# Token normalisation of the side batches in two attention stages: rows written by ScalarE instead of VectorE

### What does this kernel compute?

```python
def _layernorm(x, axis=-1, eps=1e-05):
    m = jnp.mean(x, axis=axis, keepdims=True)
    v = jnp.var(x, axis=axis, keepdims=True)
    return (x - m) / jnp.sqrt(v + eps)
...
h = h + _L2_attn_ref(_layernorm(h, axis=-1), ...)
h = h + _L2_ffn_ref(_layernorm(h, axis=-1), ...)
h = h + _L3_attn_ref(_layernorm(h, axis=-1), ...)
h = h + _L3_ffn_ref(_layernorm(h, axis=-1), ...)
```

### What was edited?

In A2 and A3 phase 1 is shared out anew. VectorE waits for `rstd` as before, but makes only the bias, minus mean times `rstd`, for six tiles in one instruction of 128x6. ScalarE then writes the six tiles of `xn` with `rstd` as scale and that as bias. VectorE waits at each phase 0 until all rows of the normalisations before are written, as the statistics reuse the same small buffers. ScalarE does its part at its own place for side jobs: in A2 ahead of the exponentials of the step after, behind the projection copies; in A3 behind the exponential of the step. The other stages keep the old way.

```diff
+ACT_NORMS = ("A2", "A3")
...
+        mrstd = sb("mrstd", [P, NT])
...
+        scale_ready = sem("scale_ready")
...
         @block.scalar
         def _(act):
-            max_n = [0]
+            max_n, scale_n = [0], [0]
+
+            def norm_result(b):
+
+                scale_n[0] += 1
+                act.wait_ge(scale_ready, scale_n[0])
+                for t in range(NT):
+                    ins = act.activation(xn[:, b * NT + t, :], h[:, b * NT + t, :], ACT.Identity,
+                                         scale=rstd[:, t:t + 1], bias=mrstd[:, t:t + 1])
+                    if t % 3 == 2:
+                        ins.then_inc(xn_ready, 1)
...
             def side_turns(stage, b, s):
                 for phase, what, q in side_jobs(stage, b, s):
+                    if phase == 1 and stage in ACT_NORMS:
+                        norm_result(q)
                     if phase == 2:
                         norm_turn(what, q)
...
+                        if stage in ACT_NORMS:
+                            dve.wait_ge(xn_ready, 2 * norm_count(what, q) - 2)
                         norm_stats(q)
-                    if phase == 1:
+                    if phase == 1 and stage in ACT_NORMS:
+                        rsqrt_var()
+                        dve.scalar_tensor_tensor(out=mrstd[:, :], in0=mv[:, :, 0], scalar=-1.0, in1=rstd[:, :],
+                                                 op0=ALU.mult, op1=ALU.mult).then_inc(scale_ready, 1)
+                    elif phase == 1:
                         norm_result(q)
```

### What does the profiler show before the change?

One profiled execution on the slowest core, in us unless ns is written; L12 is line 12 of the kernel. 1 busy time (PEld: TensorE's weight loads), 2 busy tenths in 40 slices (PEclk: granted clock), 3 DMA queues, 4 the chain that ended last, 5 costly groups with the idle time before them and its releaser, 6 DMA issues. The chain is left out here.

```text
span 1860.2 us, 34953 instructions
## 1 busy us (share of the span) xinstructions
PE 1521.6 (82%) x12224; PEld 1147.9 (62%) x12224; DVE 1076.2 (58%) x2955; ACT 812.2 (44%) x2041; POOL 458.0 (25%) x453
## 2 busy tenths in 40 slices
PE   3999999999999495898576885599365687989896
PEld 2667767767767394666473653499344544678854
DVE  2565665665666543765535876655365522568857
ACT  1555555555555062655123562255132222278811
POOL 3000000000000154310342100255464004334374
PEclk8999999999999697999696998599676898899998
DMA  8000000000000221010325001023113200012211
GB/s 215 10 1 2 4 6 1 1 10 2 1 10 2 73 67 33 15 47 12 84 55 178 11 9 52 25 71 69 37 34 95 67 1 1 7 42 61 53 53 50
DMA packets 84765, 72.84 MB, mean 39 GB/s; under 512 B 13815, under 2 KB 72488, under 8 KB 84086
## 3 DMA queue, kind: packets, MB, share of 16 engines
q1 hardware_dynamic: 74677, 50.27, 9.5%
q0 software_dynamic: 9920, 20.34, 4.7%
HBM read 52.26 MB, written 18.31 MB: 38 GB/s over the span
## 5 line engine op out<-in xcount | busy, mean ns | idle before, releaser
L442 PE MATMUL accs<-shared 128*64 128x128 f32 (+5 forms) x5066 | 422.8, 271 | 61.1 <-DVE shared L1998 47.2
L442 PEld LDWEIGHTS accs<-shared 128*64 128x64 f32 (+3 forms) x5066 | 375.8, 156 | 90.1 <-issue 61.5
L442 PE MATMUL wide<-shared 128*128 128x128 f32 (+2 forms) x3104 | 406.2, 352 | 30.1 <-ACT shared L1349 16.8
L442 PEld LDWEIGHTS wide<-shared 128*128 128x128 f32 (+2 forms) x3104 | 279.4, 179 | 118.4 <-issue 46.5
L1349 ACT ACTIVATE shared<-wide,nm 128x746 f32<-128x746 f32 x240 | 209.8, 880 | 220.6 <-DVE nm L1851 188.0
L1851 DVE TENSOR_REDUCE nm<-wide 128x1 f32<-128x746 f32 x192 | 170.4, 929 | 196.6 <-PE wide L442 196.6
L1229 POOL TENSOR_TENSOR rstd<-ve,nhalf 128x6 f32<-128x6 f32 x35 | 47.0, 1342 | 862.2 <-DVE ve L1731 849.9
L1205 POOL DMA_INDIRECT shared<-xs,idx x172 | 176.6, 1027 | 284.0 <-PE turn L690 147.2
L1349 ACT ACTIVATE shared<-wide,shared 128x128 f32<-128x128 f32 x564 | 158.4, 378 | 102.1 <-PE wide L442 69.5
L1349 ACT ACTIVATE shared<-turn 128x384 f32<-128x384 f32 (+3 forms) x318 | 158.6, 507 | 97.8 <-PE turn L557 48.8
L557 PE MATMUL turn<-ident,shared 128*128 128x128 f32 x1152 | 167.5, 281 | 2.5 <-DVE shared L1829 1.3
(11 more groups left out here) (304 smaller groups left out, 2008.4 us busy)
## 6 DMA issues: line engine op xcount, KB each, us to landing
ys<-shared SPq DMA_DIRECT2D x172, 64.0 KB, 1.5
shared<-in_L2w SPq DMA_DIRECT2D x32, 256.0 KB, 5.6
xs<-xn SPq DMA_DIRECT2D x14, 384.0 KB, 2.7
shared<-in_L3w SPq DMA_DIRECT2D x20, 256.0 KB, 5.7
shared<-in_L0w SPq DMA_DIRECT2D x16, 256.0 KB, 4.4
shared<-in_L1w SPq DMA_DIRECT2D x16, 256.0 KB, 4.6
shared<-xs,idx POOLq DMA_INDIRECT x172
w_sh<-in_sh SPq DMA_DIRECT2D x1, 2304.0 KB
```

The source lines that it names most:

```text
L442: return pe.matmul(o, l, r, start=start, stop=stop)
```

### What were the times without the change?

| quantity | before |
|---|---|
| median of 3 runs | 1859.5 us (1858.94 to 1863.88) |
| profiled execution | 1861.96 us, span 1860.2 us |
| busy over the span: TensorE, VectorE, ScalarE, GpSimd | 82%, 58%, 44%, 25% |
| stage A2, 995 to 1137 us: TensorE, VectorE, ScalarE, GpSimd busy | 118.24, 108.76, 76.89, 13.43 us; clock 0.94 |
| stage A3, 1350 to 1475 us: the same | 77.09, 78.84, 36.75, 51.24 us; clock 0.78 |
| `xn` rows by VectorE, 36 tiles in each of these stages | 9.7 us in A2 (mean 341 ns), 12.6 us in A3 (mean 425 ns) |

### What was expected?

Both attention stages were taken as bound by the step-to-step chain of scores, row maximum, exponentials and freed score buffer, with no engine full. A2's +2.0 and A3's -2.7 us made -0.7 us, or 1858.8 us, range 1854.0 to 1863.0.

### What happened to the run time?

The edit hardly moved the run time (+0.19%).

| | before | after |
|---|---|---|
| median of 14 runs each | 1861.58 us (1858.94 to 1863.97) | 1865.71 us (1861.18 to 1867.6) |
| ratio of the two | | 1.0019, 95% interval 1.0011 to 1.0028 |
| profiled execution | 1861.96 us, span 1860.2 us | 1862.23 us, span 1860.2 us |
| TensorE, VectorE, ScalarE, GpSimd busy over the span | 82%, 58%, 44%, 25% | 81%, 57%, 45%, 25% |

The kernel became slower by 0.19% (0.11% to 0.28%), about 3.5 us (the medians of the two columns differ by 4.1 us, the means by 3.6 us). The profiled executions have the same span, since a run of this kernel wanders by some 5 us. So the two traces have to be compared stage by stage and not by their ends. Steps are counted from 0, and step 12 means the time from row maximum 11 to row maximum 12.

The account below looks back on a forecast made before the run.

Parts of the forecast that it names:

- +2.0 us in stage A2: Sum for stage A2: 3.3 us lost in two steps with projections, 1.3 us gained at the four other normalisations.
- -2.7 us in stage A3: Sum for stage A3, where VectorE was said to be on the chain: its gains less 1.1 us lost to waits.
- the two projection steps: A2, expert inputs of batches 0 and 1: rows between key projection copy and exponentials delay these 1.7 us, twice, 3.3 us lost.
- The price of a row: Six tiles on ScalarE were estimated at 1.7 us, from four similar ScalarE tiles that took 1.14 us.
- the other four normalisations of A2: A2, ordinary steps: ScalarE idle, row maximum no longer 0.4 us late; 0.3 to 0.4 us gained each, 1.3 us in all.
- the way to slower: A2: ScalarE holds back the exponentials in all six normalisations, 10 us instead of 2.0, about 1867 us; chance of slower 0.10.
- the long wait for the power: A3: behind this wait, rows of 1.63 us leave VectorE, 1.4 us gained.
- two sets of statistics: A3: VectorE waits twice for ScalarE's six tiles, 0.8 us each, the first partly hidden by the 12.90 us wait; 1.1 us lost.
- The 4.46 us group of VectorE: A3: these rows leave VectorE, but TensorE waits only 1.64 us for VectorE there, so 1.6 us are gained.
- first and last normalisation: A3: moving the rows of these two off VectorE gives an estimated 0.8 us together.

### Why was the prediction wrong?

It forecast no change that matters, 1858.8 us with a range to 1863.0, from +2.0 us in stage A2 and -2.7 us in stage A3. Measured were 1865.7 us and, against the kernel before in the same comparison, +3.5 us. Of the distance to the forecast some 2 us are the level: the kernel before stood at 1861.6 us over 14 runs, where the first three had given 1859.5. The difference to before was still called wrongly.

**The main cause.** In two steps of A2 ScalarE now writes six normalised tiles (2.40 us) between the copy of the key projection and the exponentials. The exponentials free the score buffers, so TensorE's next scores wait. Step 12 went from 5.15 to 9.10 us and step 18 from 5.14 to 7.77 us. With the same instructions put ahead of the projection copies these steps took 5.8 us each and the kernel 1861.5 us, ratio 0.9992 to before (0.9983 to 1.0001), against 1.0017 (1.0008 to 1.0026) for the change in the same comparison.

**The term that failed: the two projection steps, said to cost 1.7 us each, 3.3 us in all.** The collision was seen ahead, and its size was wrong by two things. By the forecast a step with projections, net of its gain of 0.35 us, should have lost 1.3 us. Taken with the step ahead, whose 0.35 us gain belongs to the same place, steps 17 and 18 together went from 11.74 to 14.02 us, +2.28 us, and steps 11 and 12 from 11.76 to 15.35 us, +3.59 us.

- *The price of a row.* Six tiles were estimated at 1.7 us from four ScalarE tiles that took 1.14 us. Those read PSUM and had a bias alone. The rows read SBUF and have a scale and a bias operand, and six took 2.40 us. In a kernel that leaves the scale out they took 1.85 us, so 0.55 of the 0.7 us missed are the second operand's. The Trainium skill, page "ScalarE: Activation LUTs", section "What ACT_TABLE_LOAD costs", gives 280 ns + 0.833 ns an element with a bias operand, about 93 ns more for each further operand, and an overlap of about 93 ns. By that, an estimate, one tile takes 387 and 480 ns, and six take 2.4 us. The trace agrees, with 387, 478 and 2.40. The page would have given the price the nearest row couldn't.
- *The clock.* Behind the longer wait of TensorE in step 12 the granted clock was 0.50, the lower of its two levels of 1.2 and 2.4 GHz, and the scores took 2.86 us where they took 1.53 us at full clock: +1.33 us. That is the difference between the two steps (3.59 and 2.28). The prediction had no term for it. It came at step 12 in all three traces that have the full rows there, with the change in both stages twice and in A2 alone. It didn't come at step 18, where TensorE waited the same 2.23 us. Without the scale operand TensorE waited 1.67 us at step 12 and the clock stayed high there, but in that trace it was low in step 17. The Trainium skill, page "TensorE: Matmul & The Clock Gate", section "What's actually happening", says that the slow level is the default and activity releases it; the low clock behind the gap of step 12 agrees with this. Why the same gap at step 18 brought none, no run here shows.

**The gains said for the other four normalisations of A2, 0.3 to 0.4 us each, 1.3 us in all, didn't stay.** ScalarE was said to be idle there. At three of the four the row maximum came 0.35 us earlier, as forecast, but then ScalarE was still writing its rows: the exponentials started later behind their row maximum than before, by 0.4 us at step 8 (1.34 us for 0.96), by 0.7 us at step 14, where a copy for the router stands behind the rows (2.27 us for 1.54), and by 0.4 us at step 23. So step 8 became 0.35 us shorter (4.83 to 4.48), and step 9 then 0.35 us longer (4.48 to 4.83). At the first of the four (step 2) the row maximum had never waited for the rows, and nothing was gained (5.81 and 5.80 us). The timeline of A2 after, at step 8:

```profile
1037.24 2.42 ACT L1354 ACTIVATE xn<-h,mrstd,rstd 128x128 f32<-128x128 f32 x6
...
1038.22 1.77 DVE L2257 TENSOR_REDUCE nm<-wide 128x1 f32<-128x746 f32 x2 [1.01 <-PE wide L445]
...
1039.56 0.86 ACT L1362 ACTIVATE shared<-wide,nm 128x746 f32<-128x746 f32 x1
```

Of A2's +6.1 us the two pairs of steps make 5.9, and all other steps together +0.2 instead of -1.3. The prediction had named the way to slower in which ScalarE holds back the exponentials at all six places. It did so at five, at two of them by no more than the gain and at step 14 by twice the gain.

**Stage A3, forecast -2.7 us: -0.5 us.** Three terms were of about the right kind, and they were paid back:

- Behind the long wait for the power, VectorE makes only a bias of 0.17 us. Step 11 became 3.0 us shorter. Of that 1.6 us are only the longer step 10 (next point) absorbed by the wait; 1.4 us are the gain, as forecast.
- VectorE waits for ScalarE's tiles ahead of two sets of statistics. Said were 0.8 us each; it waited 2.96 us, twice, in place of 1.62 us of own rows, and steps 10 and 16 took 1.6 us more each. The first was absorbed by the wait for the power, the second was not. The timeline of A3 after, at the first of them:

```profile
1394.34 2.40 ACT L1354 ACTIVATE xn<-h,mrstd,rstd 128x128 f32<-128x128 f32 x6
...
1396.87 1.26 DVE L1734 BATCH_NORM_STATS2 st<-h 128x6 f32<-128x128 f32 x6 [2.96 <-ACT xn L1354]
```

- The 4.46 us group of VectorE is gone, for which 1.6 us were forecast. Step 17 fell from 6.62 to 2.99 us, and step 18 then rose from 3.89 to 6.42 us: 1.1 us gained over the two. In step 18 TensorE's projection ran at a clock of 0.50 and took 2.59 us, and ScalarE waited for it. In the kernel with the rows moved in A3 alone the clock was full there, the projection took 1.46 us and step 18 4.83 us. So 1.6 us of the rise go with the low clock. After, the window and then the timeline:

```profile
1443.00:1446.50 3.50, 3.50 (x12) 2.59 (x11) 1.38 (x3) 2.99 (x8) 1.50 (x2) 0.50 1.11 331
```

```profile
1444.34 2.59 PE L445 MATMUL wide<-xT,w_wqk 128*128 128x384 f32 x4
...
1446.97 0.81 ACT L1362 ACTIVATE shared<-wide 128x768 f32<-128x768 f32 x1 [0.98 <-PE wide L445]
```

- For the first and last normalisation 0.8 us of gain were estimated. The last gained 0.6 us. The first lost 1.1 us over steps 4 to 6 (11.9 us to 13.0 us). The rows stand ahead of ScalarE's copy of the turned probabilities, and VectorE then sat idle for 4.87 us. Timeline after:

```profile
1369.04 2.40 ACT L1354 ACTIVATE xn<-h,mrstd,rstd 128x128 f32<-128x128 f32 x6
...
1371.35 0.47 ACT L1362 ACTIVATE shared<-turn 128x384 f32<-128x384 f32 x1
...
1375.65 1.02 DVE L2315 SCALAR_TENSOR_TENSOR shared<-wide,shared 128x384 f32<-128x384 f32 x2 [4.87 <-issue]
```

With the rows moved in A3 alone the kernel took 1862.5 us against 1862.8 us, ratio 0.9997 (0.9987 to 1.0006). That A3 adds nothing like the loss of 3.5 us is shown; whether it gains 1 us isn't. The same code in A3 took 124.3 to 126.1 us in four traces, and A3 with VectorE's rows 125.2 and 126.9 us in two.

**What no term had: 2.2 us come back behind A2, in unchanged code.** The rows of A2 on ScalarE cost 6.1 us up to the end of A2, and 4.8 us (3.2 to 6.5) at the end of the kernel where they alone were changed. At the start of the experts of layer 2 TensorE runs at the low clock, in every trace. The stretch from A2 to A3 took 223.6 to 223.7 us in the three traces with the change's A2 and 222.7 us with the rows put ahead of the projection copies, against 225.87 and 225.86 us in the two traces with VectorE's rows in A2. The windows of TensorE there, before and then after, six microseconds each; the clock is the number behind POOL's:

```profile
1191.00:1197.00 6.00, 5.45 (x26) 5.08 (x26) 1.33 (x5) 3.46 (x9) 3.17 (x4) 0.50 0.12 33
1197.00:1203.00 6.00, 6.00 (x43) 6.00 (x43) 1.91 (x6) 2.89 (x11) 1.81 (x2) 0.76 0.16 44
```

```profile
1191.00:1197.00 6.00, 4.64 (x21) 4.06 (x21) 2.15 (x8) 0.47 (x1) 3.59 (x4) 0.50 0.16 44
1197.00:1203.00 6.00, 4.98 (x43) 4.77 (x42) 1.82 (x7) 4.89 (x16) 2.98 (x3) 0.96 0.17 45
```

After, these experts began 4 us later, yet the clock rose 2.4 us earlier in the trace, so less work fell at the low level. Counted from the last row maximum of A2, the clock rose at 74.9 us before and at 68.8 us after (68.7 us in the two other traces with the change's A2, 70.1 us with the rows put ahead of the projection copies, 74.8 us in the other with VectorE's rows there). ScalarE's first expert tile stood at 68.8 us before and 69.1 us after, its 13th at 75.5 and 73.5 us, its last at 187.0 and 185.0 us. So 2.0 of the 2.2 us arose in the few microseconds in which only one of the two kernels had the low clock. What sets the moment of the rise no run tells; this stays open.

So the sum is +6.1 (A2), -2.2 (behind it, 2.0 of that with the clock), -0.5 (A3), together +3.4 us, against +3.5 us measured. The -2.4 us ahead of A2 and -1.0 us behind A3 in the first trace stand in unchanged code; in the second trace of the change they were +1.9 and 0.0 us, and its span was 1865.4 us. That the sum comes as close as 0.1 us is luck: unchanged code in A3 alone differs by 1.7 us between two traces.

### What carries over to other kernels?

Work that is moved to an engine with idle time costs nothing only if it stands in the queue where that engine would have waited anyway. Look at what stands directly ahead of it and directly behind it at every place where it lands: here one of six places in A2 was free, three held back the exponentials by at least as much as the move had gained, and two held them back by 2.3 us net, with TensorE waiting for them. Putting the rows one job earlier there removed the loss with not one instruction less. Price the moved instruction from one with the same source memory and the same number of operands, and count a new wait of TensorE with the low clock that can follow it.

### What did the runs show of the hardware?

ScalarE's activation over 128x128 from SBUF took 478 ns with two per-partition operands and 387 ns with one.

VectorE's row group of 4.46 us in A3 (1438.09 us in the trace before) stood beside three GpSimd tensor operations on SBUF tiles. Timeline before, GpSimd:

```profile
1437.46 1.44 POOL L1290 TENSOR_TENSOR attn_w<-xT 128x754 f32<-128x754 f32 x1
1438.87 1.44 POOL L1291 TENSOR_TENSOR attn_w<-xT 128x754 f32<-128x754 f32 x1
1440.27 1.44 POOL L1292 TENSOR_TENSOR attn_w<-xT 128x754 f32<-128x754 f32 x1
```

After, the same place has VectorE's small bias instruction, 0.83 us instead of the usual 0.15, and ScalarE's rows, which take no longer than elsewhere:

```profile
1440.25 1.44 POOL L1293 TENSOR_TENSOR attn_w<-xT 128x754 f32<-128x754 f32 x1
...
1440.88 0.83 DVE L1793 SCALAR_TENSOR_TENSOR mrstd<-mv,rstd 128x6 f32<-128x6 f32 x1
...
1442.29 2.41 ACT L1354 ACTIVATE xn<-h,mrstd,rstd 128x128 f32<-128x128 f32 x6
```

The Trainium skill, page "SBUF — State Buffer", section "🔬 SBUF: two separate sides", says that VectorE and GpSimd share a pair of SBUF ports that one of them holds for a whole instruction while the other is blocked. VectorE needs the pair in its two-port modes, and also with two inputs in SBUF while GpSimd reads SBUF. ScalarE, by the same section, never waits on anyone. The three times agree with this (4.46 against 1.62 us, 0.83 against 0.15 us, 2.41 against 2.40 us); no run here took GpSimd's work away to prove it.
